# A graph layer's source gather: TensorE's share from two columns in four chunks to two in three, with six slots and unrolled loops

## The diff under test

Groups of three chunks and six slots take the place of four and eight. Two of the three chunks leave their last column to TensorE; GpSimd makes 720 gathers where it made 736. The 49 one-hot blocks of a group are made 8 and 9, 8 and 8, and 16 in its three chunks. ScalarE, VectorE, TensorE and GpSimd run all chunks unrolled in the one-window case; SyncE keeps its loop. On TensorE the first node matmul moves from the head of a chunk's work to the place behind its projection, and on ScalarE the relu behind it moves after the messages' relu. `col_f`, an operand of the messages' one-hot compare, moves from SBUF to PSUM. At the start x is loaded ahead of the other tables, in four parts, and is split (4 tiles at a time, before 12) and turned part by part, ahead of the checks on `dst`; the edge features of the slots from the third on are loaded behind x.

```diff
-SLOTS = 8
-GROUP = 4
+SLOTS = 6
+GROUP = 3
...
-    SPLIT = 12
-    BEFORE_ADD = (6, 6, 6, BLOCKS - 37)
-    AFTER_ADD = (7, 6, 6, 0)
+    SPLIT = 4
+    PARTS = 4
+    PART = XT // PARTS
+    BEFORE_ADD = (8, 8, BLOCKS - 33)
+    AFTER_ADD = (9, 8, 0)
...
+    def once(eng, step, last):
+        for t in range(last):
+            step(t, t % SLOTS, t // SLOTS + 1)
...
-        col_f = sb("col_f", [P, W])
+        col_f = node_ps[:, 2 * P:2 * P + W]
...
 sync
-            for s in range(SLOTS):
-                load(s * CHUNK, s, P, K)
-                if 0 < s < TURNS:
+            load_src(0)
+            sp.wait_ge(src_loaded[0], 16)
+            load_rest(0)
+            for s in range(1, SLOTS):
+                load_src(s)
+                if s < TURNS:
                     load_side(s * GROUP * CHUNK, s)
+            load_rest(1)
+            for j in range(PARTS):
+                sp.wait_ge(x_loaded[j], 16)
+            for s in range(2, SLOTS):
+                load_rest(s)
...
 gpsimd
-            for s in range(SLOTS):
-                pool.wait_ge(src_loaded[s], 16)
-                gather(s, P, pooled(s))
-            with pool.Fori(1, ROUNDS) as i:
-                for s in range(SLOTS):
-                    pool.wait_ge(added, i * (2 * SLOTS) + (2 * (s - SLOTS) + 2))
-                    pool.wait_ge(src_loaded[s], i * 16 + 16)
-                    pool.sem_inc(pool_steps, 1)
-                    gather(s, P, K - 1 if sided(s) else K)
-            for t in range(ROUNDS * SLOTS, CHUNKS):
+            for t in range(CHUNKS):
                 s = t % SLOTS
-                pool.wait_ge(added, 2 * (t - SLOTS) + 2)
+                if t >= SLOTS:
+                    pool.wait_ge(added, 2 * (t - SLOTS) + 2)
                 pool.wait_ge(src_loaded[s], 16 * (t // SLOTS + 1))
                 gather(s, shape_of(t)[0], pooled(t))
...
 scalar
+            act.wait_ge(src_loaded[0], 16)
+            act.dma_start(eps_col[:], eps...)
+            x_by_row = x[0:P * XT, :].rearrange("(p j) f -> p j f", j=XT)
+            for j in range(PARTS):
+                act.dma_start(x_rows[:, j * PART:j * PART + PART, :], x_by_row[:, j * PART:j * PART + PART, :]
+                              ).then_inc(x_loaded[j], 16)
...
-                if within(t, 2, CHUNKS + 2):
-                    hidden(t - 2)
                 if within(t, 0, CHUNKS):
                     copy_half(t, 0)
                     copy_half(t, 1)
                 if within(t, 1, CHUNKS + 1):
                     relu_half(t - 1, (s - 1) % SLOTS, 0)
                     relu_half(t - 1, (s - 1) % SLOTS, 1)
+                if within(t, 2, CHUNKS + 2):
+                    hidden(t - 2)
...
 scalar, vector and tensor
-                steps(eng, one_window, CHUNKS + 3)
+                once(eng, one_window, CHUNKS + 3)
...
 tensor
-            def messages(t, s, uses):
+            def messages(t, s, uses, node=None):
...
                 if within(t, 0, CHUNKS):
                     project(t)
+                if node is not None:
+                    pe.wait_ge(window_added, t - 1)
+                    if within(t, 2, CHUNKS + 1):
+                        pe.wait_ge(onehot_made, t + 0)
+                    hidden(t - 2, node)
                 if grouped(group):
                     gather_side(group, s, first_block(r), first_block(r) + BEFORE_ADD[r])
...
             def one_window(t, s, uses):
+                node = None
                 if within(t, 2, CHUNKS + 2):
                     node = pe.value_load(chunk_base_i[0:1, bass.ds(t - 2, 1)], min_val=0, max_val=TAIL)
-                    pe.wait_ge(window_added, t - 1)
-                    hidden(t - 2, node)
-                messages(t, s, uses)
+                messages(t, s, uses, node)
```

More of the change, by code:

```diff
@@ L47, in build_gnn @@
     BLOCKS = XT + 1
-    SPLIT = 12
-    assert XT % SPLIT == 0
-    BEFORE_ADD = (6, 6, 6, BLOCKS - 37)
-    AFTER_ADD = (7, 6, 6, 0)
+    SPLIT = 4
+    PARTS = 4
+    PART = XT // PARTS
+    assert XT % SPLIT == 0 and PART % SPLIT == 0 and PART % HALF == 0
+    BEFORE_ADD = (8, 8, BLOCKS - 33)
+    AFTER_ADD = (9, 8, 0)
     assert sum(BEFORE_ADD) + sum(AFTER_ADD) == BLOCKS and TURNS * BLOCKS % ONEHOTS == 0
@@ L216, in build_gnn @@
         sp_steps = sem("sp_steps")
-        pool_steps = sem("pool_steps")
         act_steps = sem("act_steps")
@@ L223, in build_gnn @@
         bias_loaded = sem("bias_loaded")
-        x_loaded = sem("x_loaded")
+        x_loaded = [sem(f"x_loaded{j}") for j in range(PARTS)]
+        x_rest_loaded = sem("x_rest_loaded")
+        eps_loaded = sem("eps_loaded")
         iotas_made = sem("iotas_made")
@@ L260, in build_gnn @@
         LAST_START = E - CHUNK
+        ROWS = FULL - FULL % 16
         BASES = slice(P, P + CHUNKS)
@@ L282, in load_side, with load_src, load_rest @@
                              ).then_inc(side_loaded[j], 16)
-            for s in range(SLOTS):
-                load(s * CHUNK, s, P, K)
-                if 0 < s < TURNS:
-                    load_side(s * GROUP * CHUNK, s)
+            def load_src(s):
+                sp.dma_start(src_idx[s][:], src[s * CHUNK:(s + 1) * CHUNK].rearrange("(p k) -> p k", k=K)
+                             ).then_inc(src_loaded[s], 16)
+            def load_rest(s):
+                sp.dma_start(dst_idx[s][:], dst[s * CHUNK:(s + 1) * CHUNK].rearrange("(p k) -> p k", k=K)
+                             ).then_inc(dst_loaded[s], 16)
+                sp.dma_start(attr[s][:], edge_attr[s * CHUNK:(s + 1) * CHUNK, :].rearrange("(p k) f -> p k f", k=K)
+                             ).then_inc(attr_loaded[s], 16)
+            load_src(0)
[4 more added lines that the diff above has]
+                if s < TURNS:
+                    load_side(s * GROUP * CHUNK, s)
+            load_rest(1)
[3 more added lines that the diff above has]
+                load_rest(s)
             with sp.Fori(1, ROUNDS) as i:
@@ L351, in _ @@
         def _(act):
-            act.dma_start(dst_rows[0:FULL, :], dst[0:FULL * CHUNK].rearrange("(t e) -> t e", e=CHUNK)
+            act.wait_ge(src_loaded[0], 16)
+            act.dma_start(eps_col[:], eps.rearrange("(a b) -> a b", a=1).to_broadcast([F, 1])
+                          ).then_inc(eps_loaded, 16)
+            x_by_row = x[0:P * XT, :].rearrange("(p j) f -> p j f", j=XT)
+            for j in range(PARTS):
+                act.dma_start(x_rows[:, j * PART:j * PART + PART, :], x_by_row[:, j * PART:j * PART + PART, :]
+                              ).then_inc(x_loaded[j], 16)
+            act.dma_start(x_rest[0:XREST, :], x[P * XT:N, :]).then_inc(x_rest_loaded, 16)
+            act.dma_start(dst_rows[0:ROWS, :], dst[0:ROWS * CHUNK].rearrange("(t e) -> t e", e=CHUNK)
+                          ).then_inc(rows_loaded, 16)
+            act.dma_start(dst_rows[ROWS:FULL, :], dst[ROWS * CHUNK:FULL * CHUNK].rearrange("(t e) -> t e", e=CHUNK)
                           ).then_inc(rows_loaded, 16)
@@ L361, in _ @@
             act.dma_start(b1_col[:], b1.rearrange("(f a) -> f a", a=1)).then_inc(bias_loaded, 16)
[L362 to L365, removed]
             act.wait_ge(eps_ready, 1)
@@ L437, in one_window @@
                     relu_half(t - 1, (s - 1) % SLOTS, 1)
+                if within(t, 2, CHUNKS + 2):
+                    hidden(t - 2)
+                if within(t, 1, CHUNKS + 1):
                     load_x(t - 1, (s - 1) % 2, base(t - 1))
@@ L459, in _ @@
             with act.If(spread == 0):
-                steps(act, one_window, CHUNKS + 3)
+                once(act, one_window, CHUNKS + 3)
                 with act.If(missing != 0):
@@ L486, in _ @@
             nc.vector.tensor_copy(first[:], first_i[:]).then_inc(consts, 1)
-            dve.wait_ge(rows_loaded, 32)
+            dve.wait_ge(eps_loaded, 16)
+            nc.vector.tensor_scalar(eps1_col[:], eps_col[:], 1.0, None, ALU.add).then_inc(eps_ready, 1)
+            for g in range(XT // SPLIT + 1):
+                if g < XT // SPLIT:
+                    at, n, of = P, SPLIT, x_rows[:, g * SPLIT:g * SPLIT + SPLIT, :]
+                    dve.wait_ge(x_loaded[g * SPLIT // PART], 16)
+                else:
+                    at, n, of = XREST, 1, x_rest[0:XREST, :].unsqueeze(1)
+                    dve.wait_ge(x_rest_loaded, 16)
+                to = pieces[0:at, g * SPLIT:g * SPLIT + n, :, :]
+                rest = [left[j][0:at, 0:n, :] for j in range(2)]
+                nc.vector.tensor_copy(to[:, :, 0, :], of).then_inc(parted, 1)
+                dve.wait_ge(parted, 5 * g + 1)
+                nc.vector.tensor_tensor(rest[0], of, to[:, :, 0, :], ALU.subtract).then_inc(parted, 1)
+                dve.wait_ge(parted, 5 * g + 2)
+                nc.vector.tensor_copy(to[:, :, 1, :], rest[0]).then_inc(parted, 1)
+                dve.wait_ge(parted, 5 * g + 3)
+                nc.vector.tensor_tensor(rest[1], rest[0], to[:, :, 1, :], ALU.subtract).then_inc(parted, 1)
+                dve.wait_ge(parted, 5 * g + 4)
```

(28 more changed lines are left out.)

## The program it belongs to

```python
def ref(x, src, dst, edge_attr, W_edge, b_edge, eps, W1, b1, W2, b2):
    ea = edge_attr @ W_edge.T + b_edge
    msg = relu(x[src] + ea)
    aggr = segment_sum(msg, dst, num_segments=6250)
    h = relu(((1.0 + eps) * x + aggr) @ W1.T + b1)
    return layernorm(x + h @ W2.T + b2, axis=-1, eps=1e-5)
```

## The kernel as it stood

| | |
|---|---|
| time, median of 3 | 990.91 us (989.07 to 991.48) |
| profiled execution | 988.05 us, span 986.2 us |
| PE, matmuls | 796.4 us busy, 81% |
| VectorE | 574.9 us, 58% |
| ScalarE | 251.8 us, 26% |
| GpSimd | 737.3 us, 75% |
| TensorE's granted clock, mean | 0.932 |
| DMA | 86.73 MB, 88 GB/s |

### Profiler output for the unedited kernel

One profiled execution on the slowest core, in us unless ns is written; L12 is line 12 of the kernel. 1 busy time (PEld: TensorE's weight loads), 2 busy tenths in 40 slices (PEclk: granted clock), 3 DMA queues, 4 the chain that ended last, 5 costly groups with the idle time before them and its releaser, 6 DMA issues.

```text
span 986.2 us, 23601 instructions
## 1 busy us (share of the span) xinstructions
PE 796.4 (81%) x6658; PEld 704.3 (71%) x6659; DVE 574.9 (58%) x2229; ACT 251.8 (26%) x604; POOL 737.3 (75%) x745
## 2 busy tenths in 40 slices
PE   0359889978979879879879879879979888898774
PEld 0248778867868768768768768768868777788674
DVE  0575666656646656646756656656656656666523
ACT  0333222212212222212212212222221221222221
POOL 5777777777777777777777777777777777777772
PEclk9979999979979989979979989998998998999975
DMA  6423434433333334434333333334433333334221
GB/s 200 112 50 83 99 95 96 98 77 81 94 78 94 96 77 97 97 77 97 92 82 89 87 84 90 94 80 95 95 79 95 88 86 90 83 95 95 48 49 22
DMA packets 100933, 86.73 MB, mean 88 GB/s; under 512 B 76322, under 2 KB 76322, under 8 KB 100724
## 3 DMA queue, kind: packets, MB, share of 16 engines
q0 software_dynamic: 23552, 36.19, 16.4%
q1 hardware_dynamic: 54432, 39.60, 15.8%
q10 hardware_dynamic: 22868, 10.15, 4.0%
HBM read 82.24 MB, written 3.61 MB: 87 GB/s over the span
## 4 chain that ended last, share of the span: by engine, by line
PE 47%; POOL 24%; issue 14%; DVE 9%; DMA 3%; ACTq 1%; DVEq 1%; POOLq 0%; ACT 0%
POOL x_src L328 24%; PE side_ps L792 20%; PE ep L773 11%; PE win L814 9%; PE tp L761 4%; DMA x_rest<-in_x 2%; PE node_ps L822 2%; DVE res L619 2%; DVE hot L578 1%; DVE onehot L593 1%; DVE sums_t L600 1%; DVE left L527 1%; DVE left L531 1%; DVEq L646 1%; DVE stats L623 0%
## 5 line engine op out<-in xcount | busy, mean ns | idle before, releaser
L328 POOL DMA_INDIRECT x_src<-in_x,src_idx x736 | 736.5, 1001 | 229.9 <-issue 221.6
L792 PE MATMUL side_ps<-pieces,hot 128*128 128x288 bf16 (+1 forms) x2254 | 313.9, 293 | 11.0 <-DVE hot L578 11.0
L792 PEld LDWEIGHTS side_ps<-pieces,hot 128*128 128x128 bf16 (+1 forms) x2254 | 224.0, 101 | 69.3 <-DVE hot L578 15.2
L773 PE MATMUL ep<-w_edge_t,attr_t 97*128 97x96 f32 x1564 | 210.0, 292 | 1.1 <-ACT attr_t L385 1.0
L773 PEld LDWEIGHTS ep<-w_edge_t,attr_t 97*128 97x128 f32 x1564 | 203.4, 209 | 7.1 <-ACT attr_t L385 5.2
L407 ACT ACTIVATE std<-mean_var,ln_eps 96x1 f32<-96x1 f32 x98 | 28.9, 295 | 662.9 <-DVE mean_var L626 662.9
L578 DVE TENSOR_SCALAR hot<-side_off 128x256 bf16<-128x256 int16 x1104 | 179.8, 252 | 2.8
L814 PE MATMUL win<-onehot,msg 128*96 128x96 f32 x1564 | 155.7, 255 | 1.9 <-DVE onehot L593 1.9
L814 PEld LDWEIGHTS win<-onehot,msg 128*96 128x96 f32 x1564 | 151.7, 172 | 4.8 <-ACT msg L394 2.1
L600 DVE TENSOR_TENSOR sums_t<-sums_t,win 96x96 f32 x98 | 24.6, 251 | 185.5 <-PE win L814 185.5
L543 DVE TENSOR_TENSOR msg<-ep,x_src 128x384 f32<-128x384 f32 x196 | 103.7, 549 | 47.3 <-DMA x_src<-in_x,src_idx 24.6
(11 more groups left out here) (68 smaller groups left out, 284.3 us busy)
## 6 DMA issues: line engine op xcount, KB each, us to landing
attr<-in_edge_attr SPq DMA_DIRECT2D x97, 384.0 KB, 3.1
x_src<-in_x,src_idx POOLq DMA_INDIRECT x736
x_win<-in_x ACTq DMA_DIRECT2D x98, 36.0 KB
out<-y ACTq DMA_DIRECT2D x98, 36.0 KB
x_rows<-in_x ACTq DMA_DIRECT2D x1, 2304.0 KB
src_idx<-in_src SPq DMA_DIRECT2D x97, 4.0 KB, 1.7
dst_idx<-in_dst SPq DMA_DIRECT2D x97, 4.0 KB
dst_rows<-in_dst ACTq DMA_DIRECT2D x1, 388.0 KB
```

Of the source, the lines that this page charges most:

```text
L328: nc.gpsimd.indirect_dma_start(out=x_src[0:pc, s, k, :], out_offset=None, in_=x, in_offset=bass.IndirectOffsetOnAxis(ap=src_idx[s][0:pc, k ...
L773: last = nc.tensor.matmul(ep[h][0:pc, j * F:j * F + F], attr_t[h][:, j * P:j * P + pc], w_edge_t[:], start=True, stop=True)
L792: last = nc.tensor.matmul(side_ps[:, c, 0:PIECES * F], hot[hot_slot(s, b)][0:at, c, :], pieces[0:at, b, :, :], start=(b == 0), stop=(b == XT))
```

## Expected

GpSimd's gathers were taken to bound the kernel: 990.9 less 20.8 for sixteen gathers plus 2 for longer ones, about 971 us. A shorter start might take some; it said 969 us, with 956 to 982 us for 8 in 10.

## Timing with the edit

Faster: a run takes 4.6% less time than it did.

The changed kernel takes 944.21 us (943.14 to 945.69, four runs) against 990.0 us of the kernel before beside it: ratio 0.9537, 95% interval 0.9517 to 0.9557.

What follows compares the result with a forecast made beforehand.

Steps and rivals of the forecast that it cites:

- GpSimd's queue of gathers sets the end, at 1.30 us a gather: GpSimd's gathers: 1001 ns each plus 0.30 us issue, queued without a hole to the last, then a 27.4 us tail.
- more one-hot work may lengthen the gathers by some 2 us: GpSimd's gathers beside VectorE: more one-hots on VectorE may lengthen them a little; some 2 us allowed in the sum.
- sixteen gathers less are worth 20.8 us at the end: GpSimd's queue: 720 gathers in place of 736, sixteen at 1.30 us, all on the path, save 20.8 us.
- TensorE stays under GpSimd with 0.7 us of room a chunk: TensorE in groups of three: about 8.8 us a chunk at full clock, against GpSimd's 9.5 us.
- unrolling costs GpSimd nothing and takes away TensorE's stall at the turn of its loop: Unrolled loops: GpSimd's gaps stay 0.30 us; TensorE's stall, after which 12 side matmuls took 3.06 us, is gone.
- a shorter start may take some of it: Start of the kernel: a shorter start may take some time off the likeliest 971 us; no separate size given.
- TensorE might fall to its lower clock: TensorE: a quarter of chunks at lower clock gives about 1110 us, a tenth near 1010; slower in all had chance 0.06.

## Review

### Why the prediction missed, and which of its steps held

**The main cause.** The constant operand of VectorE's compare that makes the messages' one-hot moved from SBUF to PSUM, and with that GpSimd's gathers no longer wait for the compare. The mean gather fell from 1001 to 954 ns, 33.8 us over 720 gathers. With the operand alone put back into SBUF the changed kernel took 970.7 us in place of 944.2, with gathers of 1014 ns; with the operand alone moved in the kernel before, that went from 990.5 to 974.7 us, with gathers of 957 ns, and none that started within a compare was lengthened. In the first of these two runs some 16 of the 43 us by which the queue of gathers ended later are not holds by the compare, but by runs of other one-hots of VectorE.

**That GpSimd's queue of gathers sets the end, at 1.30 us a gather.** The queue did set the end of the kernel before: it has hardly a hole, and the tail behind it, from the last gather's end to the end of the kernel, is 18.4 us. (The prediction took the gather at 957.90 us for the last one; the last starts at 966.88 us. As it reckoned in differences, nothing hung on it. Its sum, 990.9 less 20.8 plus 2, is 972.1 and not 971 us, which decides nothing either.) The step that failed is the price: the sum carried each of the 720 gathers left at the old 1.30 us and added 2 us for longer ones, and they took 1.26 us, 33.8 us less in all. The 1001 ns were held to be the cost of the instruction. They were the mean of some 650 gathers of about 0.95 us and of some 80 longer ones of up to 1.88 us. The spread shows a wait inside the instruction, and the diff moved the operand that caused most of it. So the queue ended 59.1 us earlier, where 18.8 us were reckoned with, and a tail longer by 16.8 us left 42.3 us of that in the span.

**That more one-hot work may lengthen the gathers by some 2 us.** They became shorter. With the operand in SBUF the mean was 1014 ns in groups of three and 984 ns in groups of four, in one profile of each, which has the forecast's sign; with the operand in PSUM the groups make no difference, 954 and 953 ns.

**That sixteen gathers less are worth 20.8 us at the end.** Mis-sized. The changed kernel with groups of four and eight slots took 949.5 us; so the groups of three brought 5.3 us. The queue did end 19.4 us earlier with them, but the tail behind it grew from 19.3 to 35.2 us.

**That TensorE stays under GpSimd with 0.7 us of room a chunk.** This failed on both sides. TensorE needs 9.18 us, not 8.8: the sum of matmuls left out the turn of a group, where it waits 0.89 and 1.02 us for VectorE's join, its new offsets and its first one-hots. Without these waits a chunk takes 8.54 us. And GpSimd, with the faster gather, needs 9.21 us, not 9.5. Some 0.03 us of room is left, too little to make up the 41 us by which TensorE starts later.

**That unrolling costs GpSimd nothing and takes away TensorE's stall at the turn of its loop.** Both held, but no gain was reckoned for it. The unrolling alone took the kernel before from 990.5 to 981.2 us, with fewer meetings of gather and compare. It may also let the faster gathers count: the move of the operand was worth 15.8 us in the kernel before, where TensorE became the limit at 9.49 us a chunk, and 28.3 us in the changed kernel with groups of four (977.8 to 949.5 us). That the unrolling makes this difference is not shown. The changed kernel also has the first node matmul in another place, and TensorE's wait in front of it, 66.9 us of the run with the operand alone moved, is gone (3.9 us). The wait at the loop's turn was 42.9 us there; in the changed kernel with groups of four, without a loop, 20.3 us remain at the turns of the groups. No run took either away alone with the operand in PSUM.

**That a shorter start may take some of it.** It did: the queue started 3.8 us earlier and lost one wait of 0.9 us. TensorE gained more: its first chunk started at 43.9 us, 63.3 before. As 98 chunks at 9.18 us from there on reach the end of the changed kernel, an estimate from these rows is that the old start would have cost up to 19 us; no run put it back.

**That TensorE might fall to its lower clock.** It did not once it ran in step: the granted clock was 1.00 from 100 to 880 us, against 0.95 before. In that stretch TensorE, with a third more side matmuls, stood idle for 55 us, against 108 us before. The stall at each turn of the loop, behind which the lower clock had been seen (0.50, that is 1.2 GHz, from 438.0 to 441.3 us, behind a wait of 4.54 us), is gone.

The Trainium skill states the rule behind the main cause, on its page "SBUF — State Buffer", section "Who interferes with whom": a VectorE instruction with two SBUF inputs contends with a GpSimd instruction that reads SBUF. The trace agrees, with 1.50 us for a gather that met the compare with two SBUF inputs and 0.94 us with one input in PSUM; the gather reads its row numbers from SBUF.

### What to carry to other kernels

Look at the spread of the instruction that sets the pace, not at its mean alone: where its long cases grow with the rest of another engine's instruction, they are waits. Where GpSimd's indirect gathers are the path, try to keep one operand of VectorE's long two-operand instructions in PSUM: it was worth 26.5 us of 970.7 us here. And when two engines run within some per cent of each other, give the saving of the first only up to the pace of the second, with that one's start and its waits at the turns counted in.

### What the runs showed of the hardware that was not expected

In the kernel before, a gather that had begun was not lengthened by a compare that started after it (45 cases, 0.95 us on the mean); one that began during a compare, with more than 0.12 us of it left and not in its first 0.04 us, was held by it and ended some 0.82 us after it (76 cases). Something like it shows in the splitting of x at the start: gathers took up to 1.88 us beside subtractions of 1.36 us between two SBUF tiles, and up to 1.29 us in the kernel after, where the tiles are cut to a third (0.56 us). Here is the timeline of GpSimd in that stretch, before and then after.

```profile
42.83 1.88 POOL L328 DMA_INDIRECT x_src<-in_x,src_idx  x1 [0.30 <-issue]
```

```profile
18.40 1.29 POOL L357 DMA_INDIRECT x_src<-in_x,src_idx  x1 [0.30 <-issue]
```

A few gathers were held with no compare running, as this one of the changed kernel with the operand back in SBUF, beside a run of nine one-hots of VectorE that have one SBUF input each and lie back to back (GpSimd, then VectorE):

```profile
352.77 1.68 POOL L357 DMA_INDIRECT x_src<-in_x,src_idx  x1 [0.30 <-issue]
```

```profile
353.04 1.29 DVE L607 TENSOR_SCALAR hot<-side_off 128x256 bf16<-128x256 int16 x9
```

Such gathers came in some 25 cases in that run, some 20 us together, and in 8 of the kernel after. They ended 0.12 to 0.14 us after the last one-hot of the run, not 0.82 us as behind a compare. Why most gathers beside such runs are not held stays open.
